# Filler matmuls beside the waits of TensorE in hashed attention

## What was changed

A helper issues matmuls of 128 x 128 bfloat16 weights and 512 columns into a bank of PSUM, which nothing reads before the unit's own matmuls overwrite it. Three stand ahead of the wait for `wm` in `counts` (units 1 to 7), four ahead of the wait for the weighted exponentials in `turn` (all units). The waits that protect the bank go ahead of them.

```diff
+def keep_busy(nc, s, bank, times):
+
+    for _ in range(times):
+        nc.tensor.matmul(s.ps[bank][:, :], s.ident16[:, :], bc(s.ones16[:, :].unsqueeze(1), [P, 4, P]), start=True, stop=True)
...
                     def counts(u):
 
-                        eng.wait_ge(wm_ready, i * UNITS + u + 1)
                         if u >= 2:
                             eng.wait_ge(p_ready, i * UNITS + u - 1)
+                        if u:
+                            keep_busy(nc, s, 5 - u % 2, 3)
+                        eng.wait_ge(wm_ready, i * UNITS + u + 1)
                         for n in range(4):
...
                     def turn(u):
-                        eng.wait_ge(p_ready, i * UNITS + u + 1)
                         if u:
                             eng.wait_ge(pT_ready, i * UNITS + u)
+                        keep_busy(nc, s, 0, 4)
+                        eng.wait_ge(p_ready, i * UNITS + u + 1)
                         for n in range(4):
```

## The computation

```python
sticker = jnp.argsort(buckets_and_t, axis=-1)
...
bk = _look_one_back(bk)
bv = _look_one_back(bv)
bkv_t = jnp.concatenate([bq_t, jnp.roll(bq_t, 1, axis=1)], axis=2)
dots = jnp.einsum('bnie,bnje->bnij', bq, bk) * d ** (-0.5)
self_mask = bq_t[:, :, :, None] == bkv_t[:, :, None, :]
dots = jnp.where(self_mask, SELF_ATTN_VAL, dots)
dots_lse = jax.nn.logsumexp(dots, axis=-1, keepdims=True)
probs = jnp.exp(dots - dots_lse)
bo = jnp.einsum('bnij,bnje->bnie', probs, bv)
...
w = jnp.exp(logits - jax.nn.logsumexp(logits, axis=1, keepdims=True))
return jnp.sum(o * w, axis=1)
```

## The kernel as it stood

| what | value |
| --- | --- |
| time, median of 3 | 8680.96 us (8668.73 to 8706.5) |
| profiled execution: its time, its span | 8698.74 us, 8697.0 us |
| the stage of the change | 3608 to 5046 us, 1438 us, 16 rounds |
| busy in the stage | PE 922.36, PEld 731.07, DVE 859.66, ACT 444.70, POOL 211.26 us |
| granted TensorE clock: whole run, the stage | 0.654, 0.54 |
| VectorE in one unit that also builds the rows of a later one | 0.69 + 0.69 + 0.69 + 2.49 + 0.69 + 0.42 us |
| turn to turn in most units | 3673.28 to 3681.31 us |
| ScalarE in one unit: wm, exponentials | 0.60, 1.26 us |
| multiplication by the counts on VectorE before a turn | 0.69 us |

### One profiled run, no edit

How to read it: one execution, slowest core, us unless ns; L and a number is a source line. 1 busy time by engine, 2 the same in 40 slices (tenths; PEclk the granted TensorE clock), 3 DMA queues, 4 the chain that set the end, 5 groups by cost and what they waited for, 6 DMA issues and landing times. The chain is left out here.

```text
span 8697.0 us, 105885 instructions
## 1 busy us (share of the span) xinstructions
PE 5256.5 (60%) x35544; PEld 4132.7 (48%) x35611; DVE 4717.5 (54%) x11971; ACT 2083.2 (24%) x4914; POOL 1378.8 (16%) x1403
## 2 busy tenths in 40 slices
PE   5777777768322210266666638488877566666585
PEld 3666666656211100255455528366657444445453
DVE  2555555562599999756565654344442333333545
ACT  1333333322000000133333313111113333333221
POOL 0000000016400000011111136311133000000155
PEclk9777777768655555555555559688859555555587
DMA  2000000005200000000000008000005121111044
GB/s 99 0 0 0 0 0 0 0 2 176 69 1 1 1 3 3 1 0 0 0 0 0 0 17 268 26 0 0 0 32 175 50 65 49 59 57 51 28 154 132
DMA packets 227963, 330.59 MB, mean 38 GB/s; under 512 B 33559, under 2 KB 145119, under 8 KB 226143
## 3 DMA queue, kind: packets, MB, share of 16 engines
q1 hardware_dynamic: 165727, 227.49, 8.6%
q0 software_dynamic: 28672, 58.78, 2.2%
q10 hardware_dynamic: 33408, 42.48, 1.3%
HBM read 197.00 MB, written 131.63 MB: 38 GB/s over the span
## 5 line engine op out<-in xcount | busy, mean ns | idle before, releaser
L503 POOL DMA_INDIRECT moe_ygot<-slot_y,moe_slot x448 | 427.6, 954 | 433.4 <-DMA slot_y<-moe_ybuf 231.2
L493 POOL DMA_INDIRECT slot_x<-moe_xn,moe_slot x448 | 432.5, 965 | 236.4 <-issue 135.4
L581 PE MATMUL bank<-moe_xT,moe_wbuf 128*128 128x256 f32 (+1 forms) x1296 | 442.8, 476 | 1.6 <-issue 1.3
L1075 PE MATMUL bank<-nys_yt,nys_um 128*128 128x128 f32 (+1 forms) x3072 | 386.9, 291 | 76.5 <-DVE nys_um L1285 76.5
L1075 PEld LDWEIGHTS bank<-nys_yt,nys_um 128*128 128x128 f32 x3072 | 382.0, 208 | 82.6 <-DVE nys_um L1285 82.6
L589 PEld LDWEIGHTS bank<-moe_wbuf,moe_hid 128*128 128x128 f32 x2960 | 366.7, 192 | 50.5 <-issue 43.0
L589 PE MATMUL bank<-moe_wbuf,moe_hid 128*128 128x128 f32 x2960 | 367.6, 275 | 0.0
L165 PE MATMUL bank<-const_ident 128*128 128x1 bf16 x353 | 68.5, 194 | 452.6 <-DVE lsk_hot L1505 248.5
L1285 DVE SCALAR_TENSOR_TENSOR nys_um<-nys_yt,nys_two 64x256 f32<-64x256 f32 x768 | 322.3, 420 | 33.1 <-ACT nys_yt L1156 13.3
L1869 DVE TENSOR_TENSOR lsa_hot<-lsa_ramp,lsa_places 128x512 bf16<-128x512 bf16 x520 | 325.1, 687 | 2.4
L827 DVE COPY moe_ybuf<-bank 128x256 f32<-128x256 f32 (+1 forms) x232 | 123.1, 531 | 362.4 <-PE bank L589 362.3
(11 more groups left out here) (451 smaller groups left out, 12745.3 us busy)
## 6 DMA issues: line engine op xcount, KB each, us to landing
e_dram<-rel_e_out SPq DMA_DIRECT2D x64, 640.0 KB
rel_e_in<-e_dram SPq DMA_DIRECT2D x256, 128.0 KB
moe_wbuf<-in_moe_pack SPq DMA_DIRECT2D x94, 256.0 KB
moe_wbuf<-in_moe_pack SPq DMA_DIRECT2D x46, 514.0 KB
moe_xbuf<-slot_x SPq DMA_DIRECT2D x92, 256.0 KB
slot_y<-moe_ybuf ACTq DMA_DIRECT2D x92, 256.0 KB
moe_xbuf<-slot_x SPq DMA_DIRECT2D x140, 128.0 KB
slot_y<-moe_ybuf ACTq DMA_DIRECT2D x140, 128.0 KB
```

Source lines behind the costliest of these rows:

```text
L493: nc.gpsimd.indirect_dma_start(out=s.xs[p][0:BLOCKS[p][1] * B, :], out_offset=bass.IndirectOffsetOnAxis(ap=slot[:, p, t:t + 1], axis=0), i ...
L503: nc.gpsimd.indirect_dma_start(out=ygot[:, n % Y_GOT, :], out_offset=None, in_=s.ys[p][0:BLOCKS[p][1] * B, :], in_offset=bass.IndirectOffs ...
L581: t.matmul(s.ps[LANES[k % len(LANES)]][:, 0:B], wbuf[:, g % W_BUFS, c * P:(c + 1) * P], xT[:, g % 2, 0:B], start=True, stop=True).then_inc ...
L1075: mm = t.matmul(s.ps[1 + b][:, k * 2 * M:k * 2 * M + width * M], um[:, b * K + k, :, :].rearrange("p h m -> p (h m)"), yt[:, b * K + k, 0: ...
```

## A guess before measuring

The prediction took the hashed attention's units to be bound by a chain through half-clocked TensorE, then by VectorE once filler raised the clock. It counted 12.5 us a round, 200 us in 16 rounds: 8480 us, range 8405 to 8610.

## On the chip

Faster: a run takes 0.77% less time than it did.

With the filler the kernel takes 8630.86 us (median of 6, 8596.47 to 8644.11) against 8687.81 us (median of 6, 8668.73 to 8706.5) before. The ratio is 0.9923 with a 95% interval of 0.9902 to 0.9943: faster by 0.8%, where 2.3% was forecast, and above the stated range of 8405 to 8610 us.

What follows compares the result with a forecast made beforehand.

Steps and rivals of the forecast that it cites:

- A unit's chain runs through TensorE at half clock, and filled waits raise the clock: Hashed attention: TensorE closes each unit's 8.03 us chain at granted clock 0.5; filling its 0.69 and 1.38 us waits raises it.
- The unit then falls to VectorE's floor of about 6.3 us: Hashed attention units: at full clock, VectorE's own 5.67 us of work plus waits bounds the unit, about 6.3 us.
- The sixth, without row building: One interval of a hashed attention round, without row building: forecast to become about 2.6 us shorter.
- 12.5 us a round, 200 us in all: Hashed attention: total gain counted over a round's intervals and the work behind the units, 200 us in 16 rounds.
- 1.7 us less in each of four intervals: Hashed attention: four of a round's seven unit intervals each shrink by 1.7 us, to about 6.3 us.
- The work behind the units: Turn, values, layer-norm turns and projections behind a round's units, also on the path: some 4 to 5 us.
- 8480 us, as though the sum of the stage were the sum of the kernel: Whole kernel: 8480 us forecast from the hashed attention's 200 us gain; chance 0.83 for faster.
- The strongest way to the other side: the clock stays at 0.5 and the filler overruns: Hashed attention: filler overruns waits by about 1 us in seven intervals of 16 rounds, about 8790 us; slower given 0.10.

## Looking back

### Why the prediction was wrong, and where it was right

The main cause of the measured outcome, 8631 us against 8688: the columns of the filler raise TensorE's mean granted clock in the hashed attention from 0.54 to 0.73, which shortens that stage by 125 us, and the filler's instructions push the loop of the relative attention, two layers later, to a place in TensorE's program from which it is fetched again in every round, which costs 53 us there. With fillers of one column, the same instructions in the same places, the hashed attention was back at 1442 us (clock 0.54), the relative attention stayed at 1454 us, and the kernel took 8739 us. With the filler kept and the relative loop put back on its old place by 81 small matmuls, the relative attention took 1402 us and the kernel 8583 us. Net of both terms the change is worth 72 us. The medians say 57; the 15 us between lie within the spread of layers that no edit touched (29 us in the first attention, 41 in the retention).

- *A unit's chain runs through TensorE at half clock, and filled waits raise the clock.* Right. Dots went from 2.07 to 1.15 us and values from 1.89 to 1.07 where the clock was up, and the fillers fitted into the waits. The Trainium skill ("TensorE: Matmul & The Clock Gate", "What's actually happening") says of the clock that "the default state is throttled, and activity releases the throttle". The traces agree: the mean clock of the stage is 0.54 with the fillers cut to one column and 0.73 with 512.
- *The unit then falls to VectorE's floor of about 6.3 us.* Here an interval is the time from one unit's multiplication by the counts on VectorE to the next unit's; a round has seven, most of them 8.03 us before. Right in the second and third, where the clock was up: 6.40 and 6.01 us, and where it was 5.75 VectorE had no wait at all. The sixth, without row building, fell to 5.88 us, where 2.6 us less (5.4) was forecast; there VectorE still waits 2.9 us for ScalarE, so that is not VectorE's floor.
- *12.5 us a round, 200 us in all.* This is the step that failed, in two ways. The parts as listed add up to 13.4 to 14.4 us (four times 1.7, 2.6, and 4 to 5 behind the units); 12.5 was carried, and the prediction does not say what was taken off. And the term was mis-sized: a round became 7.9 us shorter, 125 us in all. I counted 1.7 us less in each of four intervals, and the first of them lost 0.7 and the fifth nothing (8.02 us before and after). The fifth lies behind the long wait for VectorE's layer-norm work: TensorE stands 6.0 us in that wait and comes out of it at half clock. The wait was 4.4 us before; it grew because TensorE now arrives earlier. With 20 more fillers in it the fifth interval fell to 6.93 us and the stage by a further 30 us. The work behind the units (last turns, values and projections), for which I counted 4 to 5 us, gave 1.0 in the mean. In the ten of 15 rounds whose clock fell there (to 0.50 over the 10 us from the last turn on, in one of them) it gave 0.1 to 0.3 us, and in the five where it stayed up (0.83 over the same stretch in one of them) 2.6.
- *8480 us, as though the sum of the stage were the sum of the kernel.* The other half of the failure: the relative attention's 53 us had no term. Of the forecast gain of 200 us the medians miss 143: 75 in the hashed attention, 53 here, and the 15 of spread. The kernel before, with nothing but 47 small matmuls (94 instructions, run once) ahead of that loop, had it at 1459 us in place of 1404 and took 8742 us in its one execution.
- *The strongest way to the other side: the clock stays at 0.5 and the filler overruns.* It did not happen: the clock rose, and even the fifth interval, at half clock with all seven fillers in it, took 8.02 us as before, without the 1 us of overrun. But overrun is real: 20 more fillers ahead of a turn that had no long wait made that unit 10.56 us in place of 5.88 and the kernel 8632 us, although the stage's mean clock rose to 0.79.

How the place of a loop can matter: the packets on the instruction queue are 16 KB each, nine per round when the loop is fetched and none after the first round otherwise. The Trainium skill ("Runtime: NRT & Kernel Launch", "Instruction fetch mechanics") says that instructions come in blocks of 16 KiB, 256 instructions, that TensorE's buffer holds 128 KiB, and that a taken branch to a block outside the current window of two stalls on a fetch. The packet size and the 40.9 us of "issue" ahead of the loop's first matmul agree with that; the window of two does not, for at its old place the loop, which is longer than two blocks, ran its 15 later rounds without a packet. By the page's block size, and if blocks count from the first instruction of the compiled program, which no run shows, the loop of 1694 instructions lies in seven blocks at its old place (12385 to 14078) and in eight at the new one (12478 to 14171). By the page's buffer size eight blocks would just fit, and the traces show that the loop at the new place is fetched again. Nine packets a round are one more than eight blocks, as if one block past the loop were fetched too; that this is what no longer fits is only argued. The dependence on the place is shown by three runs: one-column fillers (1454 us), the loop put back (1402) and the kernel before with the loop moved (1459).

What stays open: whether the rest of the forecast, the starts and ends of the rounds, can be had by filler, and why the clock stays up behind the last turn in five rounds of 15. Filling the wait at the end of a round with 20 matmuls moved the fall of the clock to the next wait: the way to the next round became 1.2 us shorter and the three intervals after it 1.1 us longer.

### What to carry to other kernels

In this kernel filler matmuls paid where the waits of TensorE are short and the matmuls are on the path (intervals of 8.0 us fell to 5.9 to 6.4); one long wait per round undid them for the unit behind it, and 20 fillers ahead of data that were already there cost 4.7 us, about their own length. Price a clock change interval by interval, and ask of each wait whether the clock survives it. After any edit that changes the number of instructions ahead of a long loop, look at the instruction queue's packets and at idle time that ends on "issue" in every later loop: a loss there can come from the place alone, and here 81 small matmuls ahead of the loop took it away.

### What was not expected of the hardware

47 one-column matmuls (94 instructions) that run once, ahead of an untouched loop, made it 55 us slower (1458.9 against 1404.4 us, 203 instruction packets against 68). In seven profiled kernels the relative attention took 1401.6 to 1404.8 us or 1454.0 to 1458.9 us, and nothing between; as they put the loop near two places only, whether the loss comes as a step between them was not tried.
